# Attention with routed experts on one core: expert weights loaded by SyncE, the last chunk's sends spread over four blocks, eight output rows, biases split later

## What was changed

The ring of output rows `y_sb` has eight rows in place of four, in a tensor of its own. GpSimd sends the last chunk's rows at blocks 7 to 10, one tile (two indirect DMAs) ahead of each delivery, in place of all eight at block 8; what stood behind them moves to block 12, the four beta adds from blocks 12, 14, 16, 18 to 13, 15, 17, 19, and VectorE's `weights` from block 20 to 21. The four weight loads are issued by SyncE: the first behind the first two diagonals, the others behind the next three; the zero fills are spread 1, 1, 2, 3, 3, 0 over the steps, where there were two each in the first five. VectorE splits the expert biases at the end of the last step's list in place of its start. In the lists of the last three steps `pv0`, `pv1`, `pv2` (products with the values) `cnt0` and some `oT` pieces (turns of the outputs) stand one place earlier or later.

```diff
--- before.py
+++ after.py
@@ -43,7 +43,7 @@
 MAPW = 32
 XW = D + 2
 SPARE = 2 + SBLK[0] * P
-X_RING, S_RING, G_RING, Y_RING = 6, 3, 4, 4
+X_RING, S_RING, G_RING, Y_RING = 6, 3, 4, 8
 BROWS = 34
 
 
@@ -168,7 +168,7 @@
         e_of = sb("e_of", [P, SPANS, MAPW])
         umap = sb("umap", [1, SPANS, MAPW], I32)
         g_f = e_ring[:].rearrange("p a h c t -> p (a h) (c t)")
-        y_sb = wst[:, 1, 0:Y_RING * D].rearrange("p (n d) -> p n d", d=D)
+        y_sb = sb("y_sb", [P, Y_RING, D])
         y_got = kD[:].rearrange("p a g j t -> p (a g j t)").bitcast(F32).rearrange("p (n k d) -> p n k d", k=2, d=D)
         acc = xb
         x1b = wst[:, 0, :].rearrange("p (n d) -> p n d", d=D)
@@ -250,14 +250,21 @@
         FULL_VECTOR = ["m12", "m13", "oT0", "m14", "oT1", "m15", "m0", "m1", "shB", "m2", "m3", "fc", "m4", "m5",
                        "k0", "m6", "m7", "k1", "m8", "m9", "q0", "m10", "shA", "m11", "q1"]
 
-        FIFTH = [["m12", "v0"], ["m13", "oT0", "oT1"], ["m14", "v1"], ["m15"], ["m0"], ["attT", "m1", "shB"], ["m2", "pv0"], ["m3", "fc"], ["x0", "m4"], ["m5", "k0"], ["k1", "m6", "gate0"], ["m7", "pv1", "q0"], ["m8"], ["m9", "shA"], ["m10", "rank0", "pv2"], ["m11", "q1", "pv3"]]
-        FIFTH_VECTOR = ["n0", "m12", "m13", "oT0", "oT1", "m14", "m15", "m0", "shB", "m1", "m2", "m3", "fc", "m4", "m5", "k0", "m6", "k1", "gate0", "m7", "nA", "m8", "q0", "m9", "shA", "rank0", "m10", "m11", "q1"]
-
-        SIXTH = [["m12", "v0"], ["m13", "oT0"], ["m14", "oT1"], ["v1", "m15"], ["m0"], ["attT", "m1", "x1"], ["m2", "pv0", "shB"], ["m3", "fc"], ["gate1", "m4"], ["m5"], ["m6"], ["m7", "rank1"], ["m8"], ["pv1", "m9", "shA"], ["m10", "x2", "pv2"], ["m11", "gate2", "pv3"]]
-        SIXTH_VECTOR = ["n1", "m12", "m13", "oT0", "oT1", "m14", "m15", "nB", "m0", "m1", "m2", "shB", "m3", "fc", "m4", "m5", "gate1", "m6", "m7", "nA", "rank1", "m8", "n2", "m9", "m10", "shA", "m11", "gate2"]
-
-        LAST = [["rank2", "m12", "oT0"], ["m13", "cnt0"], ["m14", "oT1"], ["m15"], ["attT", "pref0"], [], [], ["shB", "pv0", "fc"], [], ["pv1"], [], [], [], [], [], ["pv2", "pv3"]]
-        LAST_VECTOR = ["m12", "rank2", "oT0", "m13", "m14", "oT1", "cnt0", "m15", "nB", "shB", "pref0", "fc"]
+        FIFTH = [["m12", "v0"], ["m13", "oT0", "oT1"], ["m14", "v1"], ["m15"], ["m0"], ["attT", "m1", "shB"], ["pv0", "m2"],
+                 ["m3", "fc"], ["x0", "m4"], ["m5", "k0"], ["k1", "m6", "gate0"], ["m7", "pv1", "q0"], ["m8"], ["m9", "shA"],
+                 ["pv2", "rank0", "m10"], ["m11", "q1", "pv3"]]
+        FIFTH_VECTOR = ["n0", "m12", "m13", "oT0", "m14", "m15", "oT1", "m0", "shB", "m1", "m2", "m3", "fc", "m4", "m5", "k0",
+                        "m6", "k1", "gate0", "m7", "nA", "q0", "m8", "m9", "shA", "rank0", "m10", "m11", "q1"]
+
+        SIXTH = [["m12", "v0"], ["m13", "oT0"], ["m14", "oT1"], ["v1", "m15"], ["m0"], ["attT", "m1", "x1"], ["m2", "pv0",
+                 "shB"], ["m3", "fc"], ["gate1", "m4"], ["m5"], ["pv1", "m6"], ["m7", "rank1"], ["m8"], ["m9", "shA"], ["m10",
+                 "x2", "pv2"], ["m11", "gate2", "pv3"]]
+        SIXTH_VECTOR = ["n1", "m12", "m13", "oT0", "m14", "oT1", "m15", "nB", "m0", "m1", "m2", "shB", "m3", "fc", "m4", "m5",
+                        "gate1", "m6", "m7", "nA", "rank1", "m8", "n2", "m9", "m10", "shA", "m11", "gate2"]
+
+        LAST = [["rank2", "m12"], ["m13", "oT0", "cnt0"], ["m14", "oT1"], ["m15"], ["attT", "pref0"], [], [], ["shB", "pv0",
+                "fc"], [], ["pv1"], [], [], [], [], [], ["pv2", "pv3"]]
+        LAST_VECTOR = ["m12", "rank2", "oT0", "cnt0", "m13", "m14", "oT1", "m15", "nB", "shB", "pref0", "fc", "bias"]
 
         TAIL = [["oT0", "oT1"], ["attT"], ["fc"], ["x3"], ["gate3"], ["rank3", "cnt1"], ["pref1"]]
 
@@ -330,6 +337,7 @@
         FILLS = [(0, e * UNITS[0], (e + 1) * UNITS[0] + (e == NE - 1)) for e in range(NE)] + [
             (1, 0, NE * UNITS[1] // 2), (1, NE * UNITS[1] // 2, NE * UNITS[1] + 1)]
 
+        FILLS_AFTER = (1, 1, 2, 3, 3, 0)
         FINALS = {}
         for i, what in enumerate([("C", 0), ("C", 1), ("I", 0), ("C", 2), ("I", 1), ("C", 3), ("I", 2), ("C", 4), ("I", 3), ("C", 5),
                                   ("I", 4), ("I", 5)]):
@@ -376,11 +384,24 @@
                 sp.dma_start(xg[k][first * P:after * P, :].rearrange("(n p) w -> p n w", p=P),
                              blank[:, None, :].to_broadcast([P, after - first, XW])).then_inc(emptied, 16)
 
+            def load_weights(k):
+
+                if k < 2:
+                    sp.dma_start(wst[:, k, :].rearrange("p (e h) -> p e h", e=4), w1[4 * k:4 * (k + 1)].rearrange("e d h -> d e h")).then_inc(in_w[k], 16)
+                else:
+                    sp.dma_start(w2_f[:, 4 * (k - 2):4 * (k - 1)],
+                                 w2[4 * (k - 2):4 * (k - 1)].rearrange("e (m p) d -> p e m d", p=P)).then_inc(in_w[k], 16)
+
+            load_weights(0)
             sp.wait_ge(empty, 1)
+            filled = 0
             for s in range(NB - 2):
                 diagonal(s + 2, s % 2)
-                for fill in FILLS[2 * s:2 * s + 2]:
+                if s < 3:
+                    load_weights(s + 1)
+                for fill in FILLS[filled:filled + FILLS_AFTER[s]]:
                     blank_units(*fill)
+                filled += FILLS_AFTER[s]
 
             out_tiles = out.rearrange("(n p) d -> p n d", p=P)
 
@@ -508,13 +529,13 @@
                 pool.wait_ge(nm_hi, 2 * b + k + 1)
                 nc.gpsimd.tensor_tensor(cols[:, :, :, at + 1], whole, cols[:, :, :, at], ALU.subtract).then_inc(nm_ready, 1)
 
-            def send(c):
+            def send(c, tiles):
 
                 k = span_of_chunk(c)
                 pool.wait_ge(placed, c + 1)
                 pool.wait_ge(first_kept, c + 1)
                 pool.wait_ge(x1_done, CT * (c + 1))
-                for n in range(CT * c, CT * (c + 1)):
+                for n in [CT * c + t for t in tiles]:
                     for choice in range(2):
                         nc.gpsimd.indirect_dma_start(
                             out=xg[k], out_offset=bass.IndirectOffsetOnAxis(ap=posu[:, choice, n:n + 1], axis=0),
@@ -563,10 +584,10 @@
             deviation(1)
             pool.wait_ge(emptied, 16 * len(FILLS))
             pool.wait_ge(ids_done, 1)
-            send(0)
+            send(0, range(CT))
             deviation(2)
-            send(1)
-            send(2)
+            send(1, range(CT))
+            send(2, range(CT))
             gap_exponential(0, slice(0, UNITS[0]), 3)
 
             seen = 0
@@ -590,11 +611,12 @@
             for b in range(BLOCKS):
                 if b == 2:
                     deviation(3)
-                if b == 8:
-                    send(3)
+                if 7 <= b < 7 + CT:
+                    send(3, [b - 7])
+                if b == 12:
                     gap_exponential(1, slice(UNITS[0], NT), NC)
-                if b in (12, 14, 16, 18):
-                    with_beta((b - 12) // 2)
+                if b in (13, 15, 17, 19):
+                    with_beta((b - 13) // 2)
                 deliver(b)
                 if b in FINALS:
                     part, q = FINALS[b]
@@ -606,15 +628,6 @@
 
         @block.scalar
         def _(act):
-            src = [w1[0:4].rearrange("e d h -> d e h"), w1[4:8].rearrange("e d h -> d e h"),
-                   w2[0:4].rearrange("e (m p) d -> p e m d", p=P), w2[4:8].rearrange("e (m p) d -> p e m d", p=P)]
-
-            def load_weights(k):
-                if k < 2:
-                    act.dma_start(wst[:, k, :].rearrange("p (e h) -> p e h", e=4), src[k]).then_inc(in_w[k], 16)
-                else:
-                    act.dma_start(w2_f[:, 4 * (k - 2):4 * (k - 1)], src[k]).then_inc(in_w[k], 16)
-
             act.wait_ge(in_xT[0], 16)
             nc.scalar.activation(xT_hi[:, 0:CH], xT_f[:, 0:CH], ACT.Copy).then_inc(x_hi_done, 1)
             act.wait_ge(b_zero, 7)
@@ -692,11 +705,7 @@
                 nc.scalar.activation(o_sb[:].rearrange("p g t -> p (g t)"), pO[:].rearrange("p a t -> p (a t)"),
                                      ACT.Copy).then_inc(o_done, 1)
 
-            load_weights(0)
-            load_weights(1)
             step(0, 0)
-            load_weights(2)
-            load_weights(3)
             for s in range(1, NB - 3):
                 step(s, s % 2)
             for s in range(NB - 3, NB):
@@ -868,8 +877,6 @@
                 V.tensor_copy(mv1[:, tiles, :], mv_step[:]).then_inc(mv1_done, 1)
 
             def step(s, par):
-                if s == NB - 1:
-                    output_biases()
                 for what in vector_order(s):
                     if what[0] == "m":
                         u = int(what[1:])
@@ -880,6 +887,9 @@
                         continue
                     if what[0] == "n":
                         normalise(int(what[1]))
+                        continue
+                    if what == "bias":
+                        output_biases()
```

(2 more changed lines are left out.)

## The computation

```python
def _L0_attn_ref(x, w_qkv, b_qkv, w_fc, b_fc):
    ...
    q = _rope(q)
    k = _rope(k)
    scores = jnp.einsum('bhtd,bhsd->bhts', q, k) / jnp.sqrt(jnp.float32(D))
    attn = jax.nn.softmax(scores, axis=-1)
    out = jnp.einsum('bhts,bhsd->bhtd', attn, v)
    out = jnp.transpose(out, (0, 2, 1, 3)).reshape(Bs, Ts, C)
    return out @ w_fc + b_fc

def _L0_ffn_ref(x, Wg, bg, W1, b1, W2, b2, gamma, beta):
    ...
    logits = jnp.einsum('btd,de->bte', x, Wg) + bg
    top2_vals, top2_idx = jax.lax.top_k(logits, 2)
    scores = jax.nn.softmax(top2_vals, axis=-1)
    ...
    h = jnp.einsum('btd,edh->bteh', x, W1) + b1[None, None]
    h = jax.nn.gelu(h, approximate=False)
    y = jnp.einsum('bteh,ehd->bted', h, W2) + b2[None, None]
    out = jnp.einsum('bted,bte->btd', y, combine)
    return _layer_norm(x + out, gamma, beta)
...
x = _layernorm(x + _L0_attn_ref(...), axis=-1)
x = _layernorm(x + _L0_ffn_ref(...), axis=-1)
```

## The kernel as it stood

| | |
|---|---|
| median of 3 runs | 336.66 us (336.65 to 338.11) |
| the profiled execution's own time | 337.03 us |
| its span | 334.8 us |
| granted TensorE clock, mean | 0.906 of full speed |
| busy in the span | TensorE 268.3 us (80%), VectorE 214.9 (64%), ScalarE 163.4 (49%), GpSimd 149.2 (45%) |
| chain that ended last | TensorE 54%, VectorE 17%, issue 8%, GpSimd 7%, DMA 6%, ScalarE 3%, SyncE's queue 2%, ScalarE's queue 2% |

### One profiled run, no edit

One profiled execution on the slowest core, in us unless ns is written; L12 is line 12 of the kernel. 1 busy time (PEld: TensorE's weight loads), 2 busy tenths in 40 slices (PEclk: granted clock), 3 DMA queues, 4 the chain that ended last, 5 costly groups with the idle time before them and its releaser, 6 DMA issues.

```text
span 334.8 us, 8072 instructions
## 1 busy us (share of the span) xinstructions
PE 268.3 (80%) x2538; PEld 192.5 (58%) x2538; DVE 214.9 (64%) x700; ACT 163.4 (49%) x359; POOL 149.2 (45%) x213
## 2 busy tenths in 40 slices
PE   6819994999999999879788868899499999997000
PEld 2702553656566565635444448789399989896000
DVE  4829883888889889789869524652354222998270
ACT  4600763666676766547434744344245445464212
POOL 9380220222222310107357813347886444678831
PEclk9965996999999999999985979999699999999655
DMA  7690019619090936902001121123112224601121
GB/s 205 168 299 9 0 27 246 206 32 193 17 198 13 178 54 143 153 2 73 26 32 42 57 67 42 35 62 90 50 56 81 65 66 118 202 26 58 55 94 31
DMA packets 38371, 29.88 MB, mean 89 GB/s; under 512 B 2998, under 2 KB 33718, under 8 KB 38332
## 3 DMA queue, kind: packets, MB, share of 16 engines
q1 hardware_dynamic: 33724, 20.03, 27.2%
q0 software_dynamic: 2496, 5.15, 4.6%
q10 hardware_dynamic: 2112, 4.19, 3.8%
HBM read 12.42 MB, written 14.85 MB: 81 GB/s over the span
## 4 chain that ended last, share of the span: by engine, by line
PE 54%; DVE 17%; issue 8%; POOL 7%; DMA 6%; ACT 3%; SPq 2%; ACTq 2%; POOLq 0%; DVEq 0%
PE pO L1417 10%; PE pO L1219 7%; DVE nm L791 6%; PE pR L1187 6%; PE pS L1206 6%; POOL xg L519 3%; PE pS L1395 3%; PE pS L1400 3%; PE pS L1402 3%; PE pS L1401 3%; DMA kD<-kT 2%; PE pS L1161 2%; PE pS L1167 2%; PE pS L1162 2%; PE pS L1163 2%
## 5 line engine op out<-in xcount | busy, mean ns | idle before, releaser
L678 ACT ACTIVATE e_ring<-pS 128x512 f32<-128x512 f32 x128 | 74.3, 599 | 71.2 <-PE pS L1206 61.8
L791 DVE TENSOR_REDUCE nm<-pR 128x2 f32<-128x512 f32 x128 | 84.1, 686 | 21.8 <-PE pR L1187 21.4
L529 POOL DMA_INDIRECT yg<-wst,y_to x46 | 46.3, 1006 | 45.0 <-DVE y_to L1018 30.4
L1187 PE MATMUL pR<-kD,qT 128*128 128x512 bf16 x128 | 53.1, 419 | 10.8 <-DMA kD<-kT 7.8
L1206 PE MATMUL pS<-qT,kD 128*128 128x256 bf16 x256 | 51.1, 285 | 6.3 <-ACT e_ring L678 6.1
L1417 PE MATMUL pO<-w_f,e_ring 128*128 x368 | 52.6, 287 | 0.9 <-ACT e_ring L733 0.9
L1012 DVE TENSOR_TENSOR xs_lo<-pS,xs_hi 128x128 bf16<-128x128 f32 x46 | 13.2, 287 | 54.7 <-ACT xs_hi L717 54.4
L1417 PEld LDWEIGHTS pO<-w_f,e_ring 128*128 128x128 f32 x368 | 45.5, 194 | 1.8 <-issue 1.1
L519 POOL DMA_INDIRECT xg<-x1w,posu x32 | 32.4, 1013 | 31.3 <-issue 25.2
L507 POOL CAST nm_cols<-nm 128x16 bf16<-128x16 f32 x12 | 3.0, 253 | 84.9 <-DVE nm L791 79.8
L733 ACT ACTIVATE e_ring<-pS 128x512 f32<-128x512 f32 x46 | 27.4, 597 | 26.1 <-PE pS L1402 25.6
(11 more groups left out here) (221 smaller groups left out, 514.9 us busy)
## 6 DMA issues: line engine op xcount, KB each, us to landing
xg<-blank SPq DMA_DIRECT2D x7, 780.0 KB, 9.3
x_row<-xg SPq DMA_DIRECT2D x46, 65.0 KB, 1.9
kD<-kT SPq DMA_DIRECT2D x32, 64.0 KB, 2.1
wst<-w ACTq DMA_DIRECT2D x2, 1024.0 KB, 8.5
kD<-yg SPq DMA_DIRECT2D x3, 512.0 KB, 5.2
xg<-blank SPq DMA_DIRECT2D x1, 1105.0 KB, 13.0
xg<-blank SPq DMA_DIRECT2D x1, 1040.0 KB, 8.9
xT_f<-xT SPq DMA_DIRECT2D x4, 256.0 KB, 11.3
```

The costliest lines, as they stand in the source:

```text
L529: nc.gpsimd.indirect_dma_start(out=yg[k], out_offset=bass.IndirectOffsetOnAxis(ap=y_to[:, b:b + 1], axis=0), in_=y_sb[:, b % Y_RING, :], i ...
L678: nc.scalar.activation(e_ring[:, h // 2 % 4, h % 2].rearrange("p c t -> p (c t)"), pS[:, h % 2, :], ACT.Exp, scale=SCALE).then_inc(exp_don ...
L791: V.tensor_reduce(nm[:, tc, h:h + 2], pR[:, u % 2, :].rearrange("p (h t) -> p h t", t=T), AX_X, ALU.max, negate=True).then_inc(max_done, 1)
L1187: mm(pR[:, u % 2, :], qT[:, par, g, tc * P:(tc + 1) * P], kD[:, par, g, 2 * pair:2 * pair + 2, :], start=True, stop=True).then_inc(max_sco ...
```

## Measured

Change in run time: -4.2%.

The kernel after took 322.69 us in the median of four runs (321.93 to 323.21), the kernel before 336.65 us in the same job (336.3 to 338.11): a ratio of 0.9576, 95% interval 0.9539 to 0.9613, so 14.0 us less. The span of the profiled execution fell by 13.9 us, from 334.8 to 320.9 us. The forecast was 322.5 us, but its terms did not all come out as forecast.

The account below looks back on a forecast made before the run. Four waits, in stages where TensorE is otherwise the limit, set the time. Gains of 3.5 + 5.5 + 1 + 5 = 15 us off 336.66 give 321.7; about one put back gives 322.5 us, range 317.5 to 328.

Parts of the forecast that it names:

- Step 1: Attention step 1: issuing the w2 loads holds ScalarE's queue and TensorE idles 4.59 us; issuing from SyncE gains 5.5 us.
- The start: Kernel start: first diagonal copy shares DMA engines with the w1 load while TensorE waits; loading behind the diagonals gains 3.5 us.
- The biases: VectorE's bias split, longer half 1.28 us, precedes the third chunk's places; GpSimd idled only 1.14 us; moving it gains 1 us.
- The expert blocks: Eight sends before block 8's delivery fill the four-row ring, idling ScalarE 6.35 us; eight rows and spread sends gain 5 us net.
- The forecast wait of VectorE at block 21: Expert blocks: GpSimd's backlog of some 4 us at block 19 delays the last beta add; TensorE loses about 1.5 us.
- The end shifted along: After the last expert block: the end should shift along whole.
- The strongest way to be slower: Diagonals held in SyncE's queue, 2 us in each of five steps, plus 8 us of end deliveries: about 340 us; slower 0.02.
- one in reserve: Whole kernel: about one us put back on the summed forecast for a slower start or a longer backlog.

## Afterwards

### Why the prediction was right, and which of its steps were off

The change made the kernel 14.0 us faster (336.65 to 322.69 us, ratio 0.9576). The main cause is the move of the four weight loads from ScalarE's queue to SyncE's: with that part alone, the spread zero fills with it, the kernel took 328.88 us against 336.97 us, 8.1 us less (ratio 0.9749, 0.9651 to 0.9847). What it removes is the hold of ScalarE by two w2 loads in a row (step 1 of the attention is 6.3 us shorter) and the meeting of w1's traffic with the first diagonal copy (the start is 2.8 us shorter). The second is that the last chunk's sends no longer stop the expert blocks: from the save of block 7 to that of block 45 the kernel takes 79.7 us in place of 85.8 us, 6.1 us less. The prediction, 322.5 us, named both, and its total is right; but it is a sum in which a loss that it had not foreseen is balanced by gains that it had put too low.

**Step 1, foreseen as 5.5 us, gave 6.3 us, by a narrower mechanism.** The prediction said that ScalarE's queue was held by issuing the w2 loads, so that TensorE idled and came back at a slow clock. That holds: with only the w2 loads given to SyncE, at the same time and with about the same traffic (2.60 MB from 49 to 60 us, 2.72 MB before), the step took 18.3 us in place of 24.5 us. What the prediction didn't see is that one such load holds ScalarE for only 0.8 us; the 3.93 us were those of the second of two in immediate succession. With the second load left on ScalarE but issued a step later, each took 0.8 us (0.85 and 0.76 us), step 1 took 18.7 us, and the kernel 327.81 us. Taking the loads apart gives 5.8 of the 6.3 us, the other engine 0.4 us. Why the second takes so long is open; two in a row on SyncE's queue took 2.33 us together. The Trainium skill, "DMA: Bandwidth & Descriptors", section "Issuing engines are not separate DMA queues", states that starting DMAs from several engines saves only the issue time on the sequencer, usually small beside the transfer. The trace agrees for a single load (0.8 us against a median of 8.2 us to landing), not for the second of two, whose 3.93 us of issue made, with the slow clock behind it, most of the 5.8 us.

**The start, foreseen as 3.5 us, gave 2.8 us.** The step was that the first diagonal copy shares the DMA engines with w1's 2 MB and TensorE waits for it. The copy took 6.83 us so, and VectorE's first reduction of the row maxima began at 24.21 us; with w1 behind the diagonals it begins at 20.71 us. The same section of the Trainium skill's "DMA: Bandwidth & Descriptors" states that DMAs of all issuing engines run on the same 16 DMA engines and interleave. The trace agrees: from 16 to 26 us of the kernel before, packets of ScalarE's queue (w1) took 62% and those of SyncE's queue (the diagonals) 24% of the 16 engines' time. The maxima thus begin the foreseen 3.5 us earlier, but 0.7 us of that is gone by the step's end: TensorE's clock was at half until 31.0 us, 10.3 us behind that first reduction, in place of 32.7 us, 8.5 us behind it. Nor is the gain a constant: in an execution with the w1 loads still on ScalarE they were issued only at 19.58 us, TensorE began the maxima at 19.83 us, and the first output copy came at 45.99 us, 0.4 us ahead of that of the kernel after. With the part on SyncE alone the start gained 1.8 us.

**The biases, foreseen as 1 us, show no gain of their own.** The step was that VectorE's split stood ahead of the third chunk's places, and that only the 1.14 us for which GpSimd idled there could be gained. The idle stretch is gone: from the first send of the second chunk to the last of the third it takes 19.2 to 19.3 us in the four traces with the new order, 20.3 to 21.1 us in the four with the old. But the length of step 7 does not follow it. With the mean granted clock at 0.80 or 0.81 the step took 17.0 and 17.2 us with the new order, 17.0, 17.1, 17.3 and 17.45 us with the old; the kernel after, at 16.69 us, had 0.90, and one kernel with the new order took 16.06 us at 1.00. So the 0.8 us by which step 7 is shorter are for the most part clock. The same holds for the 0.9 us of step 6: it took 22.5 to 22.6 us in six traces, two of them with the old lists, at a clock of 0.99 to 1.00, and 23.5 and 23.7 us in two, at 0.93. Only the 0.2 us of step 5 go with the lists: 23.9 us in all four traces with the new ones, 24.1 us or more with the old. Neither the biases nor the lists were tried alone, so what they are worth is open.

**The hand-over, not foreseen, cost 3.0 us.** The prediction counted nothing for the stretch between the attention and the expert blocks. From the last copy of the attention's output to the save of block 7 the kernel after needs 32.1 us, the kernel before 29.1 us. The cause is TensorE's granted clock: it stays at half until about 191.4 us, through most of block 0, and is at half again from 201.7 to 205 us, both times when TensorE had idled (2.62 us for the first fetched block, 1.62 us for the last chunk's rows). With those idle stretches filled by matmuls that nobody reads, the clock stayed full, the way from that copy to the save of block 7 took 28.3 us (182.21 to 210.46), and the kernel 318.63 us, 4.1 us less than the kernel after (ratio to the kernel before 0.9409 to 0.9530, against 0.9539 to 0.9613). The kernel before had the same two waits (2.21 and 1.62 us), a slow clock for only about 3.4 us in and behind the first (196.5 to 199.9 us; 184.6 to 191.4 us in the kernel after), and none behind the second. That second wait is 1.62 us in all seven traces in which it was not filled. In the four with the weights and fills on SyncE as in the change, one of them with the expert part of before, the clock fell behind it, and blocks 0 to 7 took 21.7 to 21.8 us from save to save; in the three others it did not, and they took 20.1 to 20.3 us. So 1.6 of the 3.0 us are lost in every kernel that has the part which gave most of the gain; what links the two is open. The Trainium skill, "TensorE: Matmul & The Clock Gate", section "What's actually happening", states that the clock depends on how busy TensorE has been and that the same kernel can run a different number of matmuls slowly from run to run. The traces agree: an idle stretch of the same 1.62 us was followed by half clock in four kernels and not in three, whose work there is the same and differs in when it happens.

**The expert blocks, foreseen as 5 us net, gave 6.1 us.** The steps were a stall of 6.35 us by the full ring of output rows, which would go, and a new wait of 1.5 us for GpSimd's backlog. The stall went as forecast: saves at 2.0 us spacing where one had idled 6.35 us. The forecast wait of VectorE at block 21 for GpSimd's last beta add is there too (the add ends at 245.14 us, the next split starts at 245.17 us) but costs 0.6 us in place of 1.5: the saves of blocks 22 and 23 stand 2.77 us apart, 2.16 before. The prediction treated the eight rows and the spreading as one remedy. Each alone does more than half of it: with four rows and spread sends the stretch takes 81.3 us, with eight rows and all eight sends at once 82.3 us, against 79.7 with both and 85.8 with neither. In the first a save still idles 2.96 us for a landing; in the second no save waits, but GpSimd is later with the beta adds and VectorE waits 2.12 us. The kernels took 323.26 and 325.38 us, and the intervals of both ratios overlap that of the whole change, so how the two remedies share the gain rests on the traces.

**The end shifted along,** as foreseen: 26.3 us behind the last save before, 26.5 us after. The strongest way to be slower, diagonals held behind weights and fills in SyncE's queue, did not occur: steps 2 to 4 take 54.82 us in both.

In sum: 2.8 + 6.3 + 1.9 - 3.0 + 6.1 - 0.2 = 13.9 us, where the prediction had 3.5 + 5.5 + 1 + 5 = 15, less one in reserve. That the total fits is luck, not reasoning: the hand-over's loss was covered by the reserve and by gains in steps 5 to 7 of which the clock gave the larger part.

### What to carry to other kernels

A DMA issue in the queue of an engine that computes is a piece of that engine's work: read its length in the queue's own rows, and look whether it is the second in a row, since the same load took 0.76 us alone and 3.93 us behind another. Where a burst of one kind of DMA blocks a ring of buffers, a longer ring and a spread burst are partly the same remedy; when the burst is only hidden by the ring, look for the next engine that waits for something behind it. When everything ahead of a short idle stretch of TensorE is moved in time, expect to lose or gain a microsecond or two of slow clock behind that stretch, whatever the change was meant to do, and read the granted clock of a stage before its length is put down to the change.

### What the runs showed of the hardware that was not expected

- A w2 load of 1 MB in 512-byte pieces was issued in 0.74 to 0.85 us when it stood alone, on ScalarE and on SyncE; the second of two took 3.93 us on ScalarE (0.85 us for the first), while the two together took 2.33 us on SyncE.
- An idle stretch of TensorE of 1.62 us was followed by half clock in four kernels (about 3.4 us of it in the kernel after) and by none in three others. Filling this stretch and one of 2.6 us with unused matmuls made the kernel 4.1 us faster.
- With the same order of work, step 6 of the attention took 22.5 and 22.6 us in two kernels at a mean granted clock of 0.99 to 1.00, and 23.5 and 23.7 us in two others at 0.93.
- The beginning of the kernel differs between executions with the same order of work there: with the w1 loads on ScalarE the attention's first output copy started at 49.15, 49.45 and 45.99 us in three kernels.
